# Perceiver layer on one core: one of two six-tile sums moved from VectorE to GpSimd, key maxima taken tile by tile

## The chip, the cores and the metric

One Trainium2 chip; the kernel runs on 1 of its cores. Times are device microseconds of one execution; the median of three runs is compared. The profile is of one execution, taken by the hardware profiler. TensorE is PE in it (PEld its weight loads), VectorE DVE, ScalarE ACT, GpSimd POOL, SyncE SP.

## The reference

Eight batch entries of 64 query rows (256 columns each) attend to contexts of 1601 rows, then to themselves, then pass a gated feed-forward layer. The cut reference:

```python
def xattn(Q, K, V, WQ, WK, WV, WO, bO):          # 16 heads of 64
    q = (Q @ WQ).reshape(N, ql, 16, 64); k = (K @ WK).reshape(N, kl, 16, 64); v = (V @ WV).reshape(N, kl, 16, 64)
    compat = jnp.einsum('nqhk,nlhk->nhql', q, k) / math.sqrt(64)
    weights = jax.nn.softmax(compat, axis=3)
    return jnp.einsum('nhqk,nkhv->nqhv', weights, v).reshape(N, ql, 1024) @ WO + bO

x = x + xattn(layernorm(x), ctx, ctx, WQ, WK, WV, WO, bO)        # ctx: (8, 1601, 256)
x = x + self_attention(layernorm(x), q_w, q_b, ..., l_w, l_b)    # softmax over the query axis
x = x + ffn(layernorm(x), w_gate, w_up, w_down)                  # (silu(gate) * up) @ down
```

The change lies in the cross-attention, which takes the first 790 us or so of the span.

## The kernel before

**Tiling.** Keys are not projected: a query is multiplied by WK (`qp`), so that scores are products of `qp` with the transposed context, and values are products of the weights with the context itself, multiplied by WV afterwards. All of these operands are split into a high fp32r part and a low part (the remainder), and each product is three matmuls. A *group* `g` is one batch entry `b = g // 4` and two of its eight pairs of heads, `u = g % 4`: 256 columns (`QW`), and 32 groups in all. The 1601 keys of an entry are 13 *tiles*: twelve of 128 and one of 65 (`JR`). Two tiles lie in one of seven PSUM *banks* (`s_bank(i)`), the last bank holding tile 12 alone.

**The pipeline.** TensorE runs `s_phase(g)`, the scores of group g (78 matmuls), and then `a_phase(g - 1)`, the values of the group before (two halves of 39). Between the scores stand: transposes of context *units* (two tiles each, `ct_units(g)`: two units in groups u = 2 and 3 for the next entry, three in u = 0 for the last tiles of its own, none in u = 1), `sums(g - 2)` and `by_wv(g - 2)`. Scores of tile 8 wait for the last unit of the group (`ct_ready`). Behind the first twelve value matmuls come `max_transposes(g)` (L1050), which wait for all maxima (`run_max`), and after twelve more `max_broadcast(g)` (L1057).

**One group's softmax.** VectorE keeps a running maximum over the tiles of a bank as TensorE fills it: `maxima(g, i)` works on both tiles of a bank (512 columns) into `m2` for banks 0 to 4, joins the two halves of `m2` after bank 4 (L750, both operands in SBUF), and takes tiles 10, 11 and 12 singly. The maximum over partitions goes by transposes; ScalarE copies the broadcast to `mb` (L514). Then per bank: VectorE subtracts `mb` into `pf` (`shift`, L770), ScalarE takes the exponential twice, into the high part `pr` and in place into `pf` (`exps`, L522 and L523), and GpSimd makes the low part (`low_part`, L412). The sum over the keys is made from `pf`: `part_sum(g, 0)` and `part_sum(g, 1)` reduce six tiles each on VectorE (L760) into `sum2`; GpSimd's `add_up(g)` adds tile 12 and the two halves into `psum_c` (L418, L420), which `sums(g)` multiplies by ones on TensorE.

**What sets the order.** Each engine runs its instructions in the order written, and semaphores join them. VectorE in group g: bank 0's maximum, `heads(g - 2)` (a reciprocal, L775, and a product), the low half of the first unit (`ct_split_lo`, L729), bank 1, `part_sum(g - 1, 1)`, the low half of the second unit, bank 2, the third unit, the other banks, `max_over_keys`, seven shifts, `part_sum(g, 0)`. In the group u = 0 GpSimd also splits the next context's rows into parts (`split_hi`, `split_lo`, L397 and L407) ahead of and behind its low parts. ScalarE in group g: `ot_copy(g - 2)`, the last two exps of the group before, the high halves of the units (`ct_split_hi`, L510), `mb`, five exps. The first shift of a group waits for the whole sum of the group before (`sum_ready`), since it overwrites `pf`. VectorE adds a bias row to `xs` in group 30 (L829).

Of the kernel before, what the change touches and what calls it, by code (L numbers as in the profile page):

```python
# [8 lines left out]
ALU = mybir.AluOpType  # L9
ACT = mybir.ActivationFunctionType  # L10
AX = mybir.AxisListType
# [6 lines left out]
def perceiver_layer(nc, x, ctx, WQ, WK, WV, WO, bO, q_w, q_b, k_w, k_b, v_w, v_b, l_w, l_b,  # L18
# [52 lines left out]
    colmax = sb("colmax", [P, 2, 2 * NT])  # L71
    colsum = sb("colsum", [P, 2, 2 * NT])
    colinv = sb("colinv", [P, 2, 2 * NT])
    m2 = sb("m2", [P, 2, QW])
    mq = sb("mq", [P, 2])
    mb = sb("mb", [P, QW])
    rb = sb("rb", [P, P])
    oT = sb("oT", [P, KD, QW])
    sum2 = sb("sum2", [P, 2, QW])
# [73 lines left out]
    with ExitStack() as es:  # L153
# [12 lines left out]
        def sem(name):  # L166
# [23 lines left out]
        shifted, exp_done, lo_done, part_sums, sum_all, sum_ready = (  # L190
            sem("shifted"), sem("exp_done"), sem("lo_done"), sem("part_sums"), sem("sum_all"), sem("sum_ready"))
# [49 lines left out]
        MAX_N = NBK + 2  # L241
# [140 lines left out]
        def _(pool):  # L382
# [32 lines left out]
            def add_up(g):  # L415

                pool.wait_ge(part_sums, 2 * g + 2)
                pool.tensor_tensor(sum2[0:JR, 1, :], sum2[0:JR, 1, :], pf[0:JR, JF, :], ALU.add).then_inc(sum_all, 1)  # L418
                pool.wait_ge(sum_all, g + 1)
                pool.tensor_tensor(psum_c[:, g % 2, :], sum2[:, 0, :], sum2[:, 1, :], ALU.add).then_inc(sum_ready, 1)  # L420
# [53 lines left out]
        def _(act):  # L474
# [87 lines left out]
            def group(g):  # L562
                if g >= 2:
                    ot_copy(g - 2)
                if g:
                    exps(g - 1, 5)
                    exps(g - 1, 6)
                for b, n in ct_units(g):
                    ct_split_hi(b, n)
# [102 lines left out]
        def _(dve):  # L672
# [59 lines left out]
            def maxima(g, i):  # L732

                dve.wait_ge(s_filled, NBK * g + i + 1)
                m = MAX_N * g
                if i == 0:
                    dve.tensor_copy(m2[:], s_bank(0)).then_inc(run_max, 1)
                elif i < NBK - 2:
                    dve.wait_ge(run_max, m + i)
                    dve.tensor_tensor(m2[:], s_bank(i), m2[:], ALU.max).then_inc(run_max, 1)  # L740
                elif i == NBK - 2:
                    for h in range(2):
                        dve.wait_ge(run_max, m + NBK - 1 + h)
                        dve.tensor_tensor(m2[:, 0, :], s_bank(i)[:, h, :], m2[:, 0, :], ALU.max).then_inc(run_max, 1)  # L744
                else:
                    dve.wait_ge(run_max, m + NBK + 1)
                    dve.tensor_tensor(m2[0:JR, 0:1, :], s_bank(i), m2[0:JR, 0:1, :], ALU.max).then_inc(run_max, 1)
                if i == NBK - 3:
                    dve.wait_ge(run_max, m + NBK - 2)
                    dve.tensor_tensor(m2[:, 0, :], m2[:, 0, :], m2[:, 1, :], ALU.max).then_inc(run_max, 1)  # L750
# [6 lines left out]
            def part_sum(g, h):  # L757

                dve.wait_ge(exp_done, NBK * g + 3 * h + 3)
                dve.tensor_reduce(sum2[:, h, :], pf[:, 6 * h:6 * h + 6, :].rearrange("p j n -> p n j"), AX.X, ALU.add  # L760
                                  ).then_inc(part_sums, 1)

            def shift(g, i):

                if i == 0:
                    dve.wait_ge(mb_ready, g + 1)
                    if g:
                        dve.wait_ge(sum_ready, g)
# [37 lines left out]
            def group(g):  # L806
                if g:
                    units = ct_units(g)
                    maxima(g, 0)
# [5 lines left out]
                    part_sum(g - 1, 1)  # L815
# [23 lines left out]
                part_sum(g, 0)  # L839
# [16 lines left out]
            part_sum(NG - 1, 1)  # L856
# [127 lines left out]
        def _(pe):  # L984
# [62 lines left out]
            def max_transposes(g):  # L1047
                pe.wait_ge(run_max, MAX_N * (g + 1))
# [386 lines left out]
```

## Time and profile before

| what | value |
|---|---|
| median of 3 runs | 916.74 us (910.7 to 919.75) |
| profiled execution | 918.28 us |
| span from first to last instruction | 916.5 us |
| busy: PE / DVE / ACT / POOL | 836.2 / 701.8 / 380.5 / 424.7 us |
| mean granted TensorE clock | 0.987 |

Matmuls are pipelined, so that a busy PE is not PE at its peak. A wait is put down to the instruction that released it; an idle engine that is not on the path costs nothing. The granted clock is a share of full speed (2.4 GHz); the other level is 1.2 GHz, so a value between 0.5 and 1 is a stretch with both. Several instructions that follow each other closely stand in one timeline row, with their count at its end.

### The profile page before, as it was taken

The numbers are of one execution on the slowest core, as the hardware profiler recorded it, in microseconds if no ns is written. First come the engines' busy times: TensorE is split into PE (matmuls) and PEld (weight loads), VectorE is DVE, ScalarE is ACT, GpSimd is POOL, SyncE is SP. The second block draws the span as 40 slices with busy tenths as digits, with TensorE's granted clock in tenths as the row PEclk, the third lists the DMA queues.
The fourth block names the chain that finished last, engine by engine and source line by source line (L and its number), as shares of the span: only waits on it lengthen the run. The fifth ranks groups of instructions, "written<-read, shape, count | busy, mean of one in ns | idle before, by whom it ended". The sixth has DMA issues, their size and how long they took to land.

```text
span 916.5 us, 17623 instructions
## 1 busy us (share of the span) xinstructions
PE 836.2 (91%) x7322; PEld 808.3 (88%) x7322; DVE 701.8 (77%) x992; ACT 380.5 (42%) x774; POOL 424.7 (46%) x360
## 2 busy tenths in 40 slices
PE   7999988999899989998999989999998989999878
PEld 6899988998899889988998989898998989988778
DVE  5887777777778677778777687878777887688885
ACT  4544443443333343344444433444444324265542
POOL 4344456444643484448444664465445967250000
PEclk9999999999999999999999999999999999999999
DMA  8100001000200010001000020002100004040000
GB/s 261 73 2 1 1 1 72 2 1 2 72 1 1 2 62 11 1 2 45 30 1 1 1 72 1 1 2 73 46 30 1 1 1 138 17 134 1 2 1 24
DMA packets 14767, 27.36 MB, mean 30 GB/s; under 512 B 2776, under 2 KB 12768, under 8 KB 13664
## 3 DMA queue, kind: packets, MB, share of 16 engines
q1 hardware_dynamic: 14400, 25.97, 8.4%
q8 instruction: 58, 0.95, 0.4%
q10 hardware_dynamic: 288, 0.26, 0.1%
q14 instruction: 21, 0.17, 0.1%
HBM read 25.71 MB, written 0.52 MB: 29 GB/s over the span
## 4 chain that ended last, share of the span: by engine, by line
PE 54%; DVE 27%; ACT 10%; issue 9%; DMA 0%; SPq 0%; DVEq 0%; ACTq 0%
PE ps L1091 23%; PE ps L1042 17%; PE ps L988 6%; DVE sum L760 6%; ACT pr L522 4%; DVE m L740 4%; ACT pf L523 3%; DVE rb L775 2%; DVE ctxA L729 2%; DVE m L750 2%; PE ps L1034 2%; DVE heads L906 1%; DVE ctxB L729 1%; ACT ctxs L531 1%; DVE m L744 1%
## 5 line engine op out<-in xcount | busy, mean ns | idle before, releaser
L412 POOL TENSOR_TENSOR pr<-pf,pr 128x512 fp32r<-128x512 f32 (+1 forms) x224 | 264.7, 1223 | 224.1 <-ACT pf L523 224.1
L1091 PE MATMUL ps<-pr,ctxs 128*128 128x256 f32 (+1 forms) x2496 | 326.6, 288 | 0.3 <-DVE q L719 0.3
L1091 PEld LDWEIGHTS ps<-pr,ctxs 128*128 128x128 f32 (+1 forms) x2496 | 310.7, 194 | 2.3 <-DVE q L719 0.6
L760 DVE TENSOR_REDUCE sum<-pf 128x256 f32<-128x1536 f32 x64 | 189.9, 2968 | 30.8 <-ACT pf L523 30.8
L1042 PE MATMUL ps<-qp,ctxA 128*128 128x256 f32 x1536 | 209.1, 287 | 0.0
L1042 PEld LDWEIGHTS ps<-qp,ctxA 128*128 128x128 f32 x1536 | 191.0, 190 | 2.2
L770 DVE TENSOR_TENSOR pf<-ps,mb 128x512 f32<-128x512 f32 (+1 forms) x224 | 129.5, 644 | 56.3 <-ACT mb L514 56.3
L522 ACT ACTIVATE pr<-pf 128x512 fp32r<-128x512 f32 (+1 forms) x224 | 132.6, 592 | 70.2 <-PE ps L1091 69.5
L1042 PE MATMUL ps<-qp,ctxB 128*128 128x256 f32 (+1 forms) x960 | 124.1, 287 | 31.7 <-DVE ctxA L729 18.1
L514 ACT ACTIVATE mb<-ps 128x256 f32<-128x256 f32 x32 | 12.3, 385 | 335.8 <-PE ps L1057 335.8
L1042 PEld LDWEIGHTS ps<-qp,ctxB 128*128 128x128 f32 (+1 forms) x960 | 116.9, 182 | 36.0 <-DVE ctxA L729 21.0
L523 ACT ACTIVATE pf<-pf 128x512 f32<-128x512 f32 (+1 forms) x224 | 131.7, 588 | 0.0
L740 DVE TENSOR_TENSOR m<-ps,m 128x512 f32<-128x512 f32 x128 | 87.7, 685 | 21.2 <-PE ps L1042 17.6
L407 POOL TENSOR_TENSOR ctxs<-raw,ctxs 128x1536 fp32r<-128x1536 f32 (+1 forms) x32 | 63.7, 2026 | 0.6
L418 POOL TENSOR_TENSOR sum<-sum,pf 65x256 f32<-65x256 f32 x32 | 23.4, 730 | 68.0 <-DVE sum L760 68.0
L397 POOL CAST ctxs<-raw 128x1536 fp32r<-128x1536 f32 (+1 forms) x18 | 15.3, 880 | 76.5 <-PE ps L1091 65.2
L744 DVE TENSOR_TENSOR m<-ps,m 128x256 f32<-128x256 f32 x64 | 27.2, 425 | 10.4 <-PE ps L1042 8.3
L775 DVE RECIPROCAL rb<-ps 128x128 f32<-128x128 f32 x32 | 30.4, 951 | 2.9 <-PE ps L1064 2.9
L754 DVE TENSOR_REDUCE mq<-ps 128x2 f32<-128x256 f32 x32 | 13.6, 425 | 24.9 <-PE ps L1050 24.9
L724 DVE TENSOR_TENSOR qp<-ps,qp 128x512 fp32r<-128x512 f32 x32 | 20.6, 686 | 14.1 <-ACT qp L506 14.1
L1023 PE MATMUL ps<-ident,raw 128*128 128x128 f32 (+1 forms) x208 | 30.9, 269 | 0.0
L988 PE MATMUL ps<-xnT,wp 128*128 128x256 f32 x192 | 28.8, 292 | 2.3 <-DVE wp L846 0.8
(107 smaller groups left out, 845.1 us busy)
## 6 DMA issues: line engine op xcount, KB each, us to landing
raw<-in_ctx_dram SPq DMA_DIRECT2D x8, 1536.0 KB
WKs<-in_L_xattn_WK_dram SPq DMA_DIRECT2D x4, 256.0 KB, 7.3
WQs<-in_L_xattn_WQ_dram SPq DMA_DIRECT2D x4, 256.0 KB, 7.5
WVs<-in_L_xattn_WV_dram SPq DMA_DIRECT2D x1, 1024.0 KB, 11.3
WOs<-in_L_xattn_WO_dram SPq DMA_DIRECT2D x1, 1024.0 KB, 5.5
nat<-in_L_attn_q_w_dram SPq DMA_DIRECT2D x1, 1024.0 KB, 5.9
nat<-in_L_attn_k_w_dram SPq DMA_DIRECT2D x1, 1024.0 KB, 9.8
nat<-in_L_attn_v_w_dram SPq DMA_DIRECT2D x1, 1024.0 KB, 11.9
```

What stands on the lines that cost most here:

```text
L407: ins = pool.tensor_tensor(dst, src, ctxs_part(k, 0, last)[0].bitcast(F32), ALU.subtract)
L412: pool.tensor_tensor(pair(pr[:, 1, :, :], i), pair(pf, i), pair(pr[:, 0, :, :], i).bitcast(F32), ALU.subtract).then_inc(lo_done, 1)
L522: act.activation(pair(pr[:, 0, :, :], i), pair(pf, i), ACT.Exp, scale=SCALE)
L523: act.activation(pair(pf, i), pair(pf, i), ACT.Exp, scale=SCALE).then_inc(exp_done, 1)
L740: dve.tensor_tensor(m2[:], s_bank(i), m2[:], ALU.max).then_inc(run_max, 1)
L744: dve.tensor_tensor(m2[:, 0, :], s_bank(i)[:, h, :], m2[:, 0, :], ALU.max).then_inc(run_max, 1)
L760: dve.tensor_reduce(sum2[:, h, :], pf[:, 6 * h:6 * h + 6, :].rearrange("p j n -> p n j"), AX.X, ALU.add).then_inc(part_sums, 1)
L770: dve.tensor_tensor(pair(pf, i), s_bank(i), mb[0:rows, :].unsqueeze(1).broadcast_to([rows, w, QW]), ALU.subtract).then_inc(shifted, 1)
L775: dve.reciprocal(rb[:], ps[:, SMB, 0:P]).then_inc(rb_ready, 1)
L988: ins = pe.matmul(out, left(a, k), right(c, k), start=(k == 0 and a + c == 0), stop=(k == n - 1 and a == 1))
L1042: ins = pe.matmul(ps[0:keys(j), j // 2, (j % 2) * QW:(j % 2 + 1) * QW], ctxT(b, c, j)[:, k, :], qp[:, qp_slot(g), a, k, :], start=(r == 0) ...
L1091: ins = pe.matmul(ps[:, OB, k * QW:(k + 1) * QW], ctxs[0:r, j, c, k * P:(k + 1) * P], pr[0:r, a, j, :], start=(j == 0 and a + c == 0), sto ...
```

## The change

VectorE sums tiles 0 to 5 of a group in one instruction (`first_sum`), at the start of the next group, into `sum_a`. GpSimd adds the other seven tiles: tiles 6 to 9 and 10, 11 in two additions of 512 columns into `sum_b`, then tile 12, then the two halves, then `sum_a`, each waiting for the one before. The maximum is kept in one half, `m1`, and taken tile by tile, 13 instructions of 256 columns out of PSUM; the joining is gone. A shift of banks 0 to 2 waits for the low part of that bank in the group before, that of bank 3 for GpSimd's third addition, and no shift waits for the whole sum. ScalarE evicts the first transposed unit of a group ahead of the last two exps of the group before. Small tiles of the later self-attention now share memory with `mb`. The diff without declarations:

```diff
@@ add_up (GpSimd)
-                pool.wait_ge(part_sums, 2 * g + 2)
-                pool.tensor_tensor(sum2[0:JR, 1, :], sum2[0:JR, 1, :], pf[0:JR, JF, :], ALU.add).then_inc(sum_all, 1)
-                pool.wait_ge(sum_all, g + 1)
-                pool.tensor_tensor(psum_c[:, g % 2, :], sum2[:, 0, :], sum2[:, 1, :], ALU.add).then_inc(sum_ready, 1)
+                n = 4 * g
+                if g:
+                    pool.wait_ge(sum_ready, g)
+                pool.tensor_tensor(sum_b[:], pair(pf, 3), pair(pf, 4), ALU.add).then_inc(sum_step, 1)
+                pool.wait_ge(sum_step, n + 1)
+                pool.tensor_tensor(sum_b[:], sum_b[:], pair(pf, 5), ALU.add).then_inc(sum_step, 1)
+                pool.wait_ge(sum_step, n + 2)
+                pool.tensor_tensor(sum_b[0:JR, 0, :], sum_b[0:JR, 0, :], pf[0:JR, JF, :], ALU.add).then_inc(sum_step, 1)
+                pool.wait_ge(sum_step, n + 3)
+                pool.tensor_tensor(sum_c[:], sum_b[:, 0, :], sum_b[:, 1, :], ALU.add).then_inc(sum_step, 1)
+                pool.wait_ge(sum_step, n + 4)
+                pool.wait_ge(sum_first, g + 1)
+                pool.tensor_tensor(psum_c[:, g % 2, :], sum_c[:], sum_a[:], ALU.add).then_inc(sum_ready, 1)
@@ group (ScalarE)
+                units = ct_units(g)
+                for b, n in units[:1]:
+                    ct_split_hi(b, n)
                 if g:
                     exps(g - 1, 5)
                     exps(g - 1, 6)
-                for b, n in ct_units(g):
+                for b, n in units[1:]:
                     ct_split_hi(b, n)
@@ maxima (VectorE)
                 dve.wait_ge(s_filled, NBK * g + i + 1)
...
+                for j in range(2 * i, min(2 * i + 2, NJ)):
+                    r = keys(j)
+                    if j == 0:
+                        dve.tensor_copy(m1[:], s_bank(i)[:, 0, :]).then_inc(run_max, 1)
+                    else:
+                        dve.wait_ge(run_max, NJ * g + j)
+                        dve.tensor_tensor(m1[0:r, :], s_bank(i)[:, j % 2, :], m1[0:r, :], ALU.max).then_inc(run_max, 1)
@@ first_sum in place of part_sum (VectorE)
+                dve.wait_ge(exp_done, NBK * g + SUM_TILES // 2)
+                if g:
+                    dve.wait_ge(sum_ready, g)
+                dve.tensor_reduce(sum_a[:], pf[:, 0:SUM_TILES, :].rearrange("p j n -> p n j"), AX.X, ALU.add
+                                  ).then_inc(sum_first, 1)
@@ shift (VectorE)
                 if i == 0:
                     dve.wait_ge(mb_ready, g + 1)
-                    if g:
-                        dve.wait_ge(sum_ready, g)
+                if i < SUM_TILES // 2 and g:
+                    dve.wait_ge(lo_done, NBK * (g - 1) + i + 1)
+                elif i == SUM_TILES // 2 and g:
+                    dve.wait_ge(sum_step, 4 * g - 1)
@@ group (VectorE)
                     units = ct_units(g)
+                    first_sum(g - 1)
                     maxima(g, 0)
...
                     maxima(g, 1)
-                    part_sum(g - 1, 1)
...
-                part_sum(g, 0)
@@ behind the last group (VectorE)
-            part_sum(NG - 1, 1)
+            first_sum(NG - 1)
```

## Rows read from the trace of the kernel before

**Rows 1.** Waits, whole span: who waited for whom, us in total, times, longest.
```profile
PE ps L1042 <- DVE ctxA L729: 18.1, 14, 1.3
...
PE ps L1050 <- DVE m L747: 15.0, 11, 2.7
...
PE ps L1042 <- DVE ctxB L729: 13.5, 7, 1.9
...
PE ps L1076 <- ACT oT L536: 7.0, 7, 1.1
...
PE ps L1057 <- DVE mq L754: 3.5, 1, 3.5
```

**Rows 2.** Timeline, u = 0 group (last row: u = 2): start, us, instruction [idle before].
```profile
299.86 3.03 DVE L760 TENSOR_REDUCE sum<-pf 128x256 f32<-128x1536 f32 x1 [1.41 <-ACT pf L523]
...
303.46 0.96 DVE L775 RECIPROCAL rb<-ps 128x128 f32<-128x128 f32 x1
...
305.86 2.88 DVE L760 TENSOR_REDUCE sum<-pf 128x256 f32<-128x1536 f32 x1
305.97 0.60 ACT L510 ACTIVATE ctxB<-ps 128x512 fp32r<-128x512 f32 x1 [1.45 <-PE ps L1023]
...
306.58 1.67 PE L1042 MATMUL ps<-qp,ctxA 128*128 128x256 f32 x12
...
308.66 0.68 DVE L729 TENSOR_TENSOR ctxB<-ps,ctxB 128x512 fp32r<-128x512 f32 x1
...
310.19 5.33 PE L1042 MATMUL ps<-qp,ctxB 128*128 128x256 f32 x30 [1.94 <-DVE ctxB L729]
...
357.47 3.81 PE L1042 MATMUL ps<-qp,ctxB 128*128 128x256 f32 x30 [1.30 <-DVE ctxA L729]
```

**Rows 3.** Timeline, the u = 1 group behind it.
```profile
334.62 4.10 POOL L407 TENSOR_TENSOR ctxs<-raw,ctxs 128x1536 fp32r<-128x1536 f32 x2
336.35 2.06 DVE L750 TENSOR_TENSOR m<-m 128x256 f32<-128x256 f32 x1
...
336.77 1.58 PE L1091 MATMUL ps<-pr,ctxs 128*128 128x256 f32 x12
338.51 0.88 DVE L744 TENSOR_TENSOR m<-ps,m 128x256 f32<-128x256 f32 x2
...
339.50 0.42 DVE L747 TENSOR_TENSOR m<-ps,m 65x256 f32<-65x256 f32 x1
...
339.98 0.44 PE L1050 MATMUL ps<-ident,m 128*128 128x128 f32 x2 [1.63 <-DVE m L747]
```

**Rows 4.** Source view of L750 and L740: duration ns min/median/max.
```profile
L750 DVE TENSOR_TENSOR m<-m x32: 424/426/3145, 30.5 to 763.4; 128x256 f32<-128x256 f32 x32
...
L740 DVE TENSOR_TENSOR m<-ps,m x128: 667/683/693, 25.9 to 762.6; 128x512 f32<-128x512 f32 x128
```

**Rows 5.** Windows: busy us of PE, PEld, DVE, ACT, POOL; then PEclk, DMA, GB/s.
```profile
312.00:316.00 4.00, 4.00 (x25) 4.00 (x24) 2.32 (x5) 0.00 (x0) 0.00 (x0) 0.64 0.00 0
```

**Rows 6.** Groups by line and form: count, busy us, mean ns, idle before.
```profile
L412 POOL TENSOR_TENSOR pr<-pf,pr 128x512 fp32r<-128x512 f32 x192 | 242.5, 1302 | 224.1 <-ACT pf L523 224.1
...
L760 DVE TENSOR_REDUCE sum<-pf 128x256 f32<-128x1536 f32 x64 | 189.9, 2968 | 30.8 <-ACT pf L523 30.8
```

**Rows 7.** Timeline, GpSimd and the shifts in the u = 1 group.
```profile
326.42 8.24 POOL L412 TENSOR_TENSOR pr<-pf,pr 128x512 fp32r<-128x512 f32 x7
...
338.69 0.72 POOL L418 TENSOR_TENSOR sum<-sum,pf 65x256 f32<-65x256 f32 x1
...
342.52 4.01 DVE L770 TENSOR_TENSOR pf<-ps,mb 128x512 f32<-128x512 f32 x7 [1.64 <-ACT mb L514]
...
345.90 6.30 POOL L412 TENSOR_TENSOR pr<-pf,pr 128x512 fp32r<-128x512 f32 x5 [5.70 <-ACT pf L523]
```

**Rows 8.** Timeline, group 30: bias additions and the broadcast behind them.
```profile
739.71 5.08 DVE L829 TENSOR_TENSOR xs<-xs,bo_row 128x256 f32<-128x256 f32 x4
...
745.18 0.69 PE L1057 MATMUL ps<-ident,mq 128*128 128x128 f32 x2 [3.48 <-DVE mq L754]
```

More of the change, by code:

```diff
@@ L70, in perceiver_layer @@
     warm = sb("warm", [P, 8])
[L71 to L74, printed above, removed]
+    m1 = sb("m1", [P, QW])
     mq = sb("mq", [P, 2])
+    mb_at = place[0]
     mb = sb("mb", [P, QW])
+    colmax, colsum, colinv = (sb(name, [P, 2, 2 * NT], at=mb_at + n * 16 * NT)
+                              for n, name in enumerate(("colmax", "colsum", "colinv")))
     rb = sb("rb", [P, P])
     oT = sb("oT", [P, KD, QW])
-    sum2 = sb("sum2", [P, 2, QW])
+    sum_a = sb("sum_a", [P, QW])
+    sum_b = sb("sum_b", [P, 2, QW])
+    sum_c = sb("sum_c", [P, QW])
     psum_c = sb("psum_c", [P, 2, QW])
@@ L189, in perceiver_layer @@
             sem("s_filled"), sem("run_max"), sem("mx_filled"), sem("mq_ready"), sem("bc_filled"), sem("mb_ready"))
-        shifted, exp_done, lo_done, part_sums, sum_all, sum_ready = (
-            sem("shifted"), sem("exp_done"), sem("lo_done"), sem("part_sums"), sem("sum_all"), sem("sum_ready"))
+        shifted, exp_done, lo_done, sum_first, sum_step, sum_ready = (
+            sem("shifted"), sem("exp_done"), sem("lo_done"), sem("sum_first"), sem("sum_step"), sem("sum_ready"))
         av_half, av_done, ot_copied, sm_filled, rb_ready, wv_filled, heads_done = (
@@ L239, in qk_dst @@
             return qp[:, s0:s1 + 1:s1 - s0, part, :, :].rearrange("p b k (t e q) -> p (k t) e b q", t=2, e=2)[:, :, e, :, :]
-        MAX_N = NBK + 2
+        SUM_TILES = 6
         def keys(j):
@@ L734, in maxima @@
                 dve.wait_ge(s_filled, NBK * g + i + 1)
[L735 to L750, printed above, removed]
+                for j in range(2 * i, min(2 * i + 2, NJ)):
[5 more added lines that the diff above has]
+                        dve.tensor_tensor(m1[0:r, :], s_bank(i)[:, j % 2, :], m1[0:r, :], ALU.max).then_inc(run_max, 1)
             def max_over_keys(g):
@@ L755, in max_over_keys, with first_sum @@
                                   ).then_inc(mq_ready, 1)
[L757 to L761, printed above, removed]
+            def first_sum(g):
+                dve.wait_ge(exp_done, NBK * g + SUM_TILES // 2)
[3 more added lines that the diff above has]
+                                  ).then_inc(sum_first, 1)
             def shift(g, i):
@@ L1047, in max_transposes @@
             def max_transposes(g):
-                pe.wait_ge(run_max, MAX_N * (g + 1))
+                pe.wait_ge(run_max, NJ * (g + 1))
                 for h in range(2):
-                    ins = pe.transpose(ps[:, WVB, QW + h * P:QW + (h + 1) * P], m2[:, 0, h * P:(h + 1) * P], ident[:])
+                    ins = pe.transpose(ps[:, WVB, QW + h * P:QW + (h + 1) * P], m1[:, h * P:(h + 1) * P], ident[:])
                 ins.then_inc(mx_filled, 1)
```

## The prediction

> **What bounds the kernel now.** I read the waits of TensorE first, because in a pipeline of 32 groups only time in which TensorE stands still can be won by moving work between the other engines. Of its stalls in the attention, five lines carry nearly all [rows 1]: scores that wait for a low half of the transposed context (18.1 us in 14 stalls, and 13.5 us in 7), transposes of the maxima that wait for VectorE's last maximum (15.0 us in 11), products with WV that wait for ScalarE (7.0 us in 7), and one broadcast (3.5 us). Sum 57.1 us. Four groups of 64 queries make a batch entry; I call them u = 0 to 3. The 14 stalls are those of u = 2 and 3, the 7 on ctxB those of u = 0, and 7 of the 11 on the maxima, the long ones, those of u = 1.
>
> Second, the timeline of a u = 0 group, for what VectorE does ahead of the stall [rows 2]. TensorE ends the scores of key tiles 0 to 7 at 306.58 + 1.67 = 308.25 us and stands until 310.19. VectorE reduced six tiles at 299.86 (part_sum, half 0), took bank 0, made the reciprocal, and at 305.86, ahead of the low half of the second unit, reduced six more (part_sum, half 1, 2.88 us). ScalarE had evicted that unit at 305.97 + 0.60 = 306.57, so the low half could have run 2.1 us sooner than 308.66. The second reduction is the direct cause of all 21 stalls of this kind.
>
> Third, the same for u = 1, where no units are split [rows 3]. VectorE's joining of the two running maxima (L750) lasts 2.06 us at 336.35, while GpSimd runs L407 from 334.62 for 4.10 us. Alone it takes 0.42: its median is 0.426 and its longest 3.145 us [rows 4]. Everything behind it is late, and TensorE waits 1.63 us. L740 does the same arithmetic with one operand in PSUM and stayed between 0.667 and 0.693 us in all 128 cases [rows 4]. So it is not VectorE's speed but a wait of an instruction with both operands in SBUF for GpSimd.
>
> Fourth, the granted clock. After a stall of 1.94 us the stretch from 312 to 316 us had 0.64, a mixture of the 1.2 and the 2.4 GHz level; the 30 score matmuls behind this stall took 5.33 us, and 3.81 us behind a stall of 1.30 us in a u = 2 group [rows 2, 5]. The difference is 1.5 us. Six stretches of the attention show such a fall, one of them behind the broadcast; the other five follow stalls of 1.8 us and more on ctxB or on the maxima.
>
> **The change part by part.**
>
> *One six-tile sum on VectorE instead of two.* The remaining one (first_sum) stands where part_sum half 0 ended before, waits for the same three exps, and costs the same: 2.97 us [rows 6]. The other falls out of the middle of the scores: 2.97 us of VectorE in each of 32 groups, on the path in 21.
>
> *Maxima tile by tile.* Before, five instructions of 512 columns at 0.68, one joining of 0.42 (or up to 3.15) and three of 256 columns. Two chained ones of 256 took 0.88 [rows 3, 4]. After it is 13 of 256 columns: from 338.51 to 339.50 are two with their hand-overs, so 0.5 each and 13 x 0.5 = 6.5 us, against 5 x 0.68 + 0.42 + 3 x 0.5 = 5.3 us before. VectorE loses at most 1.2 us per group, and no instruction of the attention's inner loop is left on it with both operands in SBUF; the bias additions of group 30 still are.
>
> Put into the u = 0 group [rows 2]: first_sum ends at 302.9; two maxima (0.9 to 1.0) to 303.8; the reciprocal (0.96) and the product for heads (0.3 by my estimate) to 305.1; the first low half (0.68) to 305.7; two maxima to 306.6, when ScalarE has just delivered; the second low half to 307.3; two maxima to 308.2; the small third low half (estimate 0.3) to 308.5. TensorE arrives at 308.25. Of 1.94 us about 0.3 stay: 13.5 - 7 x 0.3 = 11.4 us gained. For u = 2 and 3 the second low half is the last that is needed, and it is done 0.9 us before TensorE arrives, so all 18.1 us go. What is late next there is nothing: two maxima take at most 1.0 us, and TensorE needs 1.67 us for the 12 matmuls of a bank [rows 2].
>
> For u = 1 [rows 3]: with L750 gone VectorE follows TensorE bank by bank; the last tile, 0.42 us, ends some 0.5 us after its scores, and the transposes of the maxima come behind 12 value matmuls (1.58 us). That leaves 1.1 us of cover: 14.5 of 15.0 us are won, as I leave 0.5 for the first group, which has no value matmuls in that place.
>
> *GpSimd takes seven tiles.* Two additions of 512 columns, then one of 65 x 256 and two of 256. The first kind is not in the trace; the nearest is L412, the same engine, shape and two SBUF inputs at 1.302 us [rows 6]. The lower bound is its pitch, 8.24 us for six of 512 and one small one [rows 7], some 1.25; the upper end, since the output is another tile, twice 1.30. I take 1.30, for shape and operands are the same. The sum is 2 x 1.3 + 3 x 0.75 = 4.9 us against 1.5, so 3.4 us more per group. The work that hides it is the wait for the next exps. The tightest place is u = 1, where L407 runs ahead of the sums: they start at 338.69, so the third addition, which ends the reading of pf, ends at 338.69 + 3.4 = 342.1, and the last at 343.6 [rows 7]. The shifts began at 342.52 with the stall of 1.63; without it they begin at 340.9 at a pitch of 0.6, so bank 3 is wanted at 342.7. Cover 0.6 us; and the exps reach bank 3 only after those of bank 0, which end as the next low parts begin, at 345.90 and without the stall at 344.3, so 1.6 us more. GpSimd itself is wanted at 344.3 and free at 343.6: cover 0.7 us. Price if the cover goes: 1 us per us late, in 7 groups.
>
> The Trainium skill (GPSIMD Engine Reference, 4.1 Engine selection) speaks against this part: elementwise work with two inputs belongs on VectorE, GpSimd being about half as fast. Weighed by the rows, 3.4 us more on GpSimd stand against the 2.97 us that VectorE is spared, so by engine time alone the change loses 0.4 us per group, some 13 us in all; by TensorE's waits it costs nothing while GpSimd has its idle time.
>
> *Shifts wait bank by bank.* Banks 0 to 2 wait for the low part of the group before, which ended some 8 us earlier in u = 1 (326.42 + 8.24 against 342.52, [rows 7]). Nothing is gained by it: mb is the last to come in every group. Behind a waiting shift stand the later shifts and the exps; covered as above.
>
> *First transposed unit evicted ahead of two exps on ScalarE.* The low half that needs it comes behind the reciprocal and heads on VectorE in any case; two exps are some 0.6 us later, and GpSimd wants them in turn, 1.3 us apart. Zero both ways.
>
> *Group 30's bias additions.* Four take 5.08 us at 739.71 beside GpSimd, and TensorE waits 3.48 us for the maxima's broadcast [rows 8]. They begin up to a microsecond sooner, as VectorE's maxima end sooner: I take 0.7 us, from bounds of 0 and 1.5, and the fall of the clock behind it stays.
>
> *Clock.* Five falls of 1.5 us lose the stall ahead of them: 7.5 us.
>
> **The sum.** 18.1 + 11.4 + 14.5 + 0.7 + 7.5 = 52.2 us. The profiled execution took 918.28 us (span 916.5), so 866.1: 866 us. That execution stands 1.5 us above the median of 916.74; runs from 910.7 to 919.75 would fit a differing number of clock falls, of which the changed kernel should have few.
>
> **The rivals.** *GpSimd becomes late in the u = 0 and 1 pair.* For it: it runs without a pause from 326.42 to 339.4 there [rows 7]. Against it: the cover above and the known pitch. If the big additions take twice 1.30, pf is free 2.6 us later and the low parts begin 1.9 us past their cover: 7 x 2 = 14, so 880 us. The GPSIMD page of the Trainium skill, cited above, points this way.
>
> *The stall on the maxima stays.* If a chain of 13 dependent steps lags the scores in u = 1 by as much as L750 did, some 13 of the 15.0 us and three falls of the clock stay: 866 + 13 + 4.5 = 883 us. Against it: at most 1.0 us per bank against 1.67.
>
> *Slower: GpSimd holds VectorE up in the new maxima.* One mechanism: what befell L750 befalls every instruction that reads m1 or pf from SBUF while GpSimd adds. GpSimd now adds for 4.9 us in the middle of the maxima; VectorE's cover to the transposes is 1.1 us, so TensorE would lose 3.8 us in 31 groups, 118 us: some 984 us. It decides against the change from 2.8 us of delay per group (1.1, and the 52.2 / 31 = 1.7 us that a group gains). Against it: L740 and its spread [rows 4], during L407 too. The Trainium skill (SBUF — State Buffer, Who interferes with whom) says the same: a VectorE instruction with at most one SBUF input does not contend with GpSimd, one with two does, and this trace agrees (0.667 to 0.693 us, against up to 3.145 us).
>
> *More is won.* If the waits for ScalarE (7.0 us) shrink as well: 858 us. Nothing in the diff touches the order ahead of them.
>
> **How the numbers follow.** Forecast 0.70; GpSimd late 0.08; maxima stall stays 0.10; more won 0.07; slower by the lock 0.03; something that eats the whole gain 0.02. The range from 856 to 886 us takes in the cases from 858 to 883 with a little beside them. About 1% is what runs of this kernel can tell from no change (they spread over 9 us). Faster by over 1% has all cases but the last two, and I keep something for a wait that I do not see: 0.93, within 1% 0.03, slower 0.04.
>
> **What would show it.** In the profile of the changed kernel: no wait of L1042 for ctxA, a remnant of about 2 us for ctxB; no group of TensorE transposes waiting for maxima above 0.5 us but in the first groups; every maximum between 0.41 and 0.43 us whatever GpSimd does; GpSimd's additions of 512 columns at 1.3 us, busy time up by about 107 us; the waits for oT still 7 us; one fall of the clock in the attention. Wrong would be shifts waiting for GpSimd, maxima of over 1 us, or low parts that keep the values waiting.

## The result and the profile after

The changed kernel takes 854.64 us (median of 4 runs, 853.49 to 855.03), the kernel before 915.88 us (4 runs, 910.7 to 919.75): a ratio of 0.933, 95% interval 0.9285 to 0.9381. The forecast was 866.0 us with a range from 856 to 886. The direction came as forecast, and the stalls went for the reasons given; the gain was larger than the sum, and the time lies 1.4 us below the lower end of the range. The profiled execution took 854.68 us (span 852.9, mean granted clock 0.998), which is 63.6 us less than the profiled execution before; the sum had 52.2.

Line numbers have moved: scores are L1050 now (L1042 before), transposes of the maxima L1058 (L1050), their broadcast L1065 (L1057), products with WV L1084 (L1076), maxima L755, low halves L743, low parts L414, the large six-tile sum L767, bias additions L838.

The page, part 1, busy us of each engine after, with its share of the span and the number of instructions:

```profile
PE 821.1 (96%) x7322; PEld 798.4 (94%) x7322; DVE 609.9 (72%) x1088; ACT 381.2 (45%) x774; POOL 531.6 (62%) x456
```

VectorE is 91.9 us less busy and GpSimd 106.9 us more (424.7 before; the working had 107).

The waits after, whole span (who waited for whom, us in total, times, longest):

```profile
POOL pr L414 <- ACT pf L534: 141.0, 34, 12.5
...
PEld ps L1084 <- issue: 8.5, 7, 1.4
...
PE ps L1084 <- ACT oT L547: 7.1, 7, 1.2
...
PEld ps L1050 <- DVE ctxB L743: 2.1, 7, 0.3
...
DVE pf L779 <- POOL sum_b L426: 1.2, 2, 0.7
PEld ps L1099 <- POOL pr L414: 1.0, 2, 0.5
...
PE ps L1058 <- DVE m L755: 0.4, 1, 0.4
```

Against [rows 1]: the 14 stalls on ctxA are gone, of the 7 on ctxB a remnant of 0.3 us each stands, one wait for a maximum is left, and the products with WV wait as before. GpSimd still waits 141 us for exps. Two short waits for GpSimd are new: a shift of groups 30 and 31 each waits for its sums, and the values of the last group wait twice for a low part.

The timeline of a u = 1 group after (start, us, instruction, idle before), the counterpart of [rows 3, 7]:

```profile
308.11 3.92 POOL L409 TENSOR_TENSOR ctxs<-raw,ctxs 128x1536 fp32r<-128x1536 f32 x2
308.35 0.88 DVE L755 TENSOR_TENSOR m<-ps,m 128x256 f32<-128x256 f32 x2 [0.53 <-PE ps L1050]
309.76 1.41 DVE L755 TENSOR_TENSOR m<-ps,m 128x256 f32<-128x256 f32 x3 [0.53 <-PE ps L1050]
...
311.69 0.38 PE L1058 MATMUL ps<-ident,m 128*128 128x128 f32 x2
...
311.99 1.29 POOL L422 TENSOR_TENSOR sum_b<-pf 128x512 f32<-128x512 f32 x1
...
314.17 4.00 DVE L779 TENSOR_TENSOR pf<-ps,mb 128x512 f32<-128x512 f32 x7 [1.64 <-ACT mb L525]
...
316.34 0.74 POOL L431 TENSOR_TENSOR psum_c<-sum_c,sum_a 128x256 f32<-128x256 f32 x1
...
317.57 1.31 POOL L414 TENSOR_TENSOR pr<-pf,pr 128x512 fp32r<-128x512 f32 x1 [0.49 <-ACT pf L534]
```

The maxima now run at their usual pace beside L409, with VectorE waiting for TensorE; the transposes at 311.69 start without a wait. GpSimd ends its sums at 317.08 and then stands idle for 0.49 us, where the working had 0.7 us of cover. The source view of L755 (duration ns min/median/max over all 384) says the same of every group:

```profile
L755 DVE TENSOR_TENSOR m<-ps,m x384: 414/425/427, 22.6 to 699.7; 128x256 f32<-128x256 f32 x192
```

In group 30, whose four bias additions had taken 5.08 us [rows 8], the timeline after (from a window that begins at 676 us) has:

```profile
674.92 7.05 POOL L414 TENSOR_TENSOR pr<-pf,pr 128x512 fp32r<-128x512 f32 x5
...
679.95 1.42 DVE L838 TENSOR_TENSOR xs<-xs,bo_row 128x256 f32<-128x256 f32 x4
...
682.21 0.38 PE L1065 MATMUL ps<-ident,mq 128*128 128x128 f32 x2
```

The additions take 1.42 us, and the broadcast waits for nothing. Windows of the attention after (us of PE, PEld, DVE, ACT, POOL; granted clock, DMA share, GB/s):

```profile
200.00:400.00 200.00, 197.01 (x1781) 192.88 (x1780) 141.73 (x244) 87.30 (x174) 142.96 (x123) 1.00 0.06 19
400.00:600.00 200.00, 197.85 (x1790) 193.80 (x1790) 143.44 (x246) 87.18 (x176) 139.44 (x124) 1.00 0.07 25
```

No stretch of the attention has a lower clock any more. One fall is left, in the feed-forward part, where a window from 816 to 820 us has 0.78; the kernel before has one there too (0.69 from 880 to 884 us).

**Where the 63.6 us come from.** I compared the intervals between the starts of successive groups' transposes of the maxima, group by group, in the two traces. What five falls of the clock cost stands in its own row; the sixth, in group 31, is in the row of groups 30 and 31.

| place | forecast | measured |
|---|---|---|
| u = 2, 3: low half of ctxA (14 groups, 1.55 to 1.63 each) | 18.1 | 22.1 |
| u = 0: low half of ctxB (7 groups, 1.81 to 1.84 each) | 11.4 | 12.8 |
| maxima, in u = 1 (1.75 to 1.93; group 5: 2.84) and the first two groups | 13.7 | 16.1 |
| groups 30 and 31 (0.59 and 5.68) | 1.5 | 6.3 |
| five falls of the clock | 7.5 | 7.7 |
| what lies behind the attention | 0 | -1.4 |
| sum | 52.2 | 63.6 |

The forecast's 14.5 us for the maxima are split here, since 0.8 of them belong to groups 30 and 31. Of the 1.4 us lost behind the attention, 1.0 lie at the two late low parts of the last group: matched from the last transposes on, TensorE falls 0.97 us behind the kernel before at these two waits (719.07 and 720.36 us).

### The profile page after: what moved, and what is told of

Its sections match the earlier page's. It is cut to its first block, busy times and chain, and to the rows that moved or that the text cites. A ratio compares the mean times of both kernels' runs of the same rounds, so it can differ in the third digit from the quotient of the medians.

```text
span 852.9 us, 17878 instructions
## 1 busy us (share of the span) xinstructions
PE 821.1 (96%) x7322; PEld 798.4 (94%) x7322; DVE 609.9 (72%) x1088; ACT 381.2 (45%) x774; POOL 531.6 (62%) x456
## 4 chain that ended last, share of the span: by engine, by line
PE 74%; POOL 9%; DVE 7%; ACT 6%; issue 2%; DMA 0%; SPq 0%; ACTq 0%; POOLq 0%; DVEq 0%
PE ps L1050 29%; PE ps L1099 28%; PE ps L996 6%; POOL pr L414 4%; PE ps L1031 3%; ACT pr L533 2%; PE ps L1084 2%; PE ps L1042 2%; DVE heads L914 2%; ACT pf L534 1%; ACT ctxs L542 1%; POOL headsP L444 1%; PE ps L1072 1%; POOL ctxs L409 1%; DVE m L755 1%
## 5 line engine op out<-in xcount | busy, mean ns | idle before, releaser
L414 POOL TENSOR_TENSOR pr<-pf,pr 128x512 fp32r<-128x512 f32 (+1 forms) x224 | 266.6, 1222 | 141.7 <-ACT pf L534 141.0
L1099 PE MATMUL ps<-pr,ctxs 128*128 128x256 f32 (+1 forms) x2496 | 321.7, 285 | 0.6 <-POOL pr L414 0.6
L1099 PEld LDWEIGHTS ps<-pr,ctxs 128*128 128x128 f32 (+1 forms) x2496 | 305.9, 191 | 2.7 <-POOL pr L414 1.0
L1050 PE MATMUL ps<-qp,ctxA 128*128 128x256 f32 x1536 | 209.1, 287 | 0.0
L755 DVE TENSOR_TENSOR m<-ps,m 128x256 f32<-128x256 f32 (+1 forms) x384 | 162.5, 423 | 58.5 <-PE ps L1050 46.7
L1050 PEld LDWEIGHTS ps<-qp,ctxA 128*128 128x128 f32 x1536 | 190.9, 190 | 2.2
L1050 PE MATMUL ps<-qp,ctxB 128*128 128x256 f32 (+1 forms) x960 | 119.4, 281 | 0.7
L767 DVE TENSOR_REDUCE sum_a<-pf 128x256 f32<-128x1536 f32 x32 | 96.7, 3023 | 28.1 <-ACT pf L534 28.1
L1050 PEld LDWEIGHTS ps<-qp,ctxB 128*128 128x128 f32 (+1 forms) x960 | 113.8, 178 | 2.2 <-DVE ctxB L743 2.1
L409 POOL TENSOR_TENSOR ctxs<-raw,ctxs 128x1536 fp32r<-128x1536 f32 (+1 forms) x32 | 62.9, 1989 | 0.6
L424 POOL TENSOR_TENSOR sum_b<-sum_b,pf 128x512 f32<-128x512 f32 x32 | 41.3, 1291 | 2.5
L422 POOL TENSOR_TENSOR sum_b<-pf 128x512 f32<-128x512 f32 x32 | 41.3, 1290 | 0.0
L738 DVE TENSOR_TENSOR qp<-ps,qp 128x512 fp32r<-128x512 f32 x32 | 20.6, 687 | 13.6 <-ACT qp L517 13.6
## 6 DMA issues: line engine op xcount, KB each, us to landing
nat<-in_L_attn_v_w_dram SPq DMA_DIRECT2D x1, 1024.0 KB, 12.1
```

The source lines that it names most:

```text
L409: ins = pool.tensor_tensor(dst, src, ctxs_part(k, 0, last)[0].bitcast(F32), ALU.subtract)
L414: pool.tensor_tensor(pair(pr[:, 1, :, :], i), pair(pf, i), pair(pr[:, 0, :, :], i).bitcast(F32), ALU.subtract).then_inc(lo_done, 1)
L422: pool.tensor_tensor(sum_b[:], pair(pf, 3), pair(pf, 4), ALU.add).then_inc(sum_step, 1)
L755: dve.tensor_tensor(m1[0:r, :], s_bank(i)[:, j % 2, :], m1[0:r, :], ALU.max).then_inc(run_max, 1)
L767: dve.tensor_reduce(sum_a[:], pf[:, 0:SUM_TILES, :].rearrange("p j n -> p n j"), AX.X, ALU.add).then_inc(sum_first, 1)
L1050: ins = pe.matmul(ps[0:keys(j), j // 2, (j % 2) * QW:(j % 2 + 1) * QW], ctxT(b, c, j)[:, k, :], qp[:, qp_slot(g), a, k, :], start=(r == 0) ...
```

## Experiments

All of them compute the whole layer. Ratios are against the kernel before, run beside them. Periods are the intervals between the transposes of the maxima, as above.

**1 to 3: parts of the change in the kernel before.** The first takes the maxima tile by tile, and nothing else:

```diff
-    two tiles per instruction into m2, and the joining L750
+    for j in range(2 * i, min(2 * i + 2, NJ)):
+        dve.tensor_tensor(m2[0:r, 0, :], s_bank(i)[:, j % 2, :], m2[0:r, 0, :], ALU.max)
```

> The kernel before, with nothing changed but the maxima, taken tile by tile (13 instructions of 256 columns, no joining of two halves in SBUF). Theory (the long wait for the maxima in the u = 1 groups is the joining, L750, held up by GpSimd): those seven waits, 13.0 us of TensorE's idle time, go, with the three falls of the clock behind them (4.6 us); VectorE reaches the second low half of the context some 0.5 us later in 21 groups, since part_sum stays in its place, so 21 stalls grow by 0.3 to 0.5 us each (6 to 10 us). Sum 905 to 912 us against 916. Every maximum lasts 0.41 to 0.43 us whatever GpSimd does. Rival (VectorE's own time sets that wait, not GpSimd): the waits stay, and with more VectorE time the kernel is slower, 920 us or more.

Measured: 912.45 us, ratio 1.001 (0.9983 to 1.0038). No gain. Its waits:

```profile
PE ps L1033 <- DVE ctxA L729: 21.2, 14, 1.6
...
PE ps L1033 <- DVE ctxB L729: 16.6, 7, 2.4
```

The periods of u = 1 fall by 1.3 to 1.5 us (group 5: 2.4), and TensorE's waits for maxima shrink from 15.0 to 4.3 us; but the two other stalls grow by 3.1 us each in total, since five instructions of 512 columns have become ten that take longer in all. With falls of the clock set aside, the periods of u = 2 and 3 rise by 0.1 to 0.3, those of u = 0 by 0.4 us, and the groups lose most of what u = 1 wins, some 7 of 11 us. The other 4 us don't show in the median.

The second leaves both sums on VectorE and only moves the one in the middle of the scores behind the low halves:

```diff
                     maxima(g, 1)
-                    part_sum(g - 1, 1)
                     if units: ct_split_lo(*units[1])
                     maxima(g, 2)
                     if len(units) > 2: ct_split_lo(*units[2])
+                    part_sum(g - 1, 1)
```

> The kernel before, with nothing changed but the place of the second six-tile sum on VectorE: behind bank 2's maximum and the group's last low half instead of ahead of the second low half. GpSimd gets no work. Theory (the 21 stalls of the scores are a matter of order): the weight loads' gaps of 21.0 + 15.0 us go but for about 2, with two falls of the clock (3 us); the sum now delays the last maxima, of which the value matmuls ahead of the transposes cover about 1.1 us, so 0.3 to 0.8 us come back in each of 21 groups (6 to 17 us); u = 1 keeps its waits. 885 to 900 us. Rival (the sum has to leave VectorE for anything to be won): the whole 2.97 us less 1.1 us of cover comes back in each group, 915 us or more.

Measured: 900.91 us, ratio 0.9879 (0.9822 to 0.9935). The third has both edits.

> The kernel before with both: maxima tile by tile, and the second six-tile sum behind bank 2 and the last low half. Theory (GpSimd's part is needed because VectorE then has too little room in the scores): the scores' stalls and the u = 1 joining go, but the 13 maxima and the sum end 1.0 to 1.7 us after the transposes want them, in all groups: 31 waits for the maxima, 30 to 45 us together: 888 to 903 us. Rival (order and the lock are the whole story, GpSimd's additions are not needed): within 8 us of the changed kernel's 854.6 us.

Measured: 899.36 us, ratio 0.9858 (0.9811 to 0.9905). In experiment 2 (first two rows) and experiment 3 (last row) the matmuls no longer wait for a low half (in experiment 3 the weight loads keep 0.3 us on ctxB in 7 groups), and in its place:

```profile
PEld ps L1050 <- DVE m L747: 41.4, 32, 1.8
PE ps L1050 <- DVE m L747: 34.9, 32, 1.6
```

```profile
PE ps L1041 <- DVE m L741: 31.7, 32, 1.6
```

So the sum in the middle of the scores was the cause of the 21 stalls, as the forecast said; taking it out of there without taking it off VectorE moves the stall to the maxima, in every group. A u = 2 group of experiment 2 shows it:

```profile
345.57 2.95 DVE L760 TENSOR_REDUCE sum<-pf 128x256 f32<-128x1536 f32 x1
348.44 1.48 DVE L740 TENSOR_TENSOR m<-ps,m 128x512 f32<-128x512 f32 x2
...
352.01 0.44 PE L1050 MATMUL ps<-ident,m 128*128 128x128 f32 x2 [1.20 <-DVE m L747]
```

Of the gain of some 61 us, the place of the sum alone gives 10.5, and 12.1 with the maxima tile by tile; the rest needs the 2.97 us per group to leave VectorE.

**4: the changed kernel with paired maxima and the joining.**

```diff
-    13 maxima of one tile into m1
+    five of two tiles into m2, the joining, three of one tile
```

To make room for `m2`, GpSimd joins its halves in place in `sum_b` and not into `sum_c`.

> The changed kernel with the old maxima: pairs of 512 columns into two halves, joined in SBUF behind bank 4; GpSimd keeps its seven tiles. Theory (an instruction of VectorE with two operands in SBUF waits for GpSimd): the joining is held for 1.5 to 3 us in u = 1 (GpSimd's split of the context) and for up to 1.3 us in the others (its additions of 512 columns); u = 1 gets its waits and some falls of the clock back, 13 to 20 us, the others 0 to 0.5 us each: 868 to 888 us. Rival (taking the maxima tile by tile is worth nothing, the sum's move was all): 854 us or up to 2 us less, as VectorE has less to do.

Measured: 867.4 us, ratio 0.951 (0.946 to 0.956), some 12.8 us above the changed kernel and just under the expected range. The joining's source view, and the timeline of the same u = 1 group as above:

```profile
L764 DVE TENSOR_TENSOR m<-m x32: 424/744/3226, 30.5 to 713.1; 128x256 f32<-128x256 f32 x32
```

```profile
313.55 3.92 POOL L409 TENSOR_TENSOR ctxs<-raw,ctxs 128x1536 fp32r<-128x1536 f32 x2
313.80 0.69 DVE L754 TENSOR_TENSOR m<-ps,m 128x512 f32<-128x512 f32 x1 [0.72 <-PE ps L1059]
314.53 3.23 DVE L764 TENSOR_TENSOR m<-m 128x256 f32<-128x256 f32 x1
317.43 1.45 POOL L422 TENSOR_TENSOR sum_b<-pf 128x512 f32<-128x512 f32 x1
```

The joining, with both operands in SBUF, waits until GpSimd has ended both its instructions at L409 (313.55 + 3.92 = 317.47, joining until 317.76); the maximum just ahead of it, one operand in PSUM, took its usual 0.69 us beside the same L409. TensorE's transposes wait 12.9 us in 10 groups, and the periods of u = 1 rise by 1.2 and 2.2 us alternately, 12.7 us in all; the others rise by nearly nothing but in group 30 (1.2 us) and at one fall of the clock (1.5 us in group 6). The same edit that was worth nothing in the median alone (experiment 1) is worth this much once VectorE has room in the other groups: the parts don't add up one by one.

**5: the changed kernel again**, beside experiments 6 to 8.

> The changed kernel itself, beside the three that follow. 854 to 855 us with a spread of about 2 us, as its only fall of the clock lies in the feed-forward part.

Measured: 854.81 us, ratio 0.9348 (0.9298 to 0.9398).

**6: the first shift waits for the whole sum, as before the change.**

```diff
-                if i < SUM_TILES // 2 and g:
-                    dve.wait_ge(lo_done, NBK * (g - 1) + i + 1)
-                elif i == SUM_TILES // 2 and g:
-                    dve.wait_ge(sum_step, 4 * g - 1)
+                if i == 0 and g:
+                    dve.wait_ge(sum_ready, g)
```

> The changed kernel with the old wait: the first shift of a group waits for the whole sum of the group before, no bank-wise waits. The prediction put the new waits at zero. Theory now (they carry the longer sum on GpSimd): in u = 1 GpSimd's last addition ends at 317.1 us of the changed kernel's trace where the first shift stood at 314.2, so shifts come 2.9 us and exps 1.4 us later there; the next group's first_sum and low halves are late by the same, of which 0.3 to 0.9 us are covered: 0.5 to 1.1 us in each of 7 groups, and up to 2 us in groups 30 and 31: 858 to 864 us. Rival (the prediction's): mb or GpSimd's cover hides it, under 1 us of difference.

Measured: 865.77 us, ratio 0.9465 (0.9422 to 0.9509): 11.0 us more than the changed kernel, above what was expected. Its waits, and the first of the late sums in the timeline of a u = 1 group:

```profile
DVE pf L777 <- POOL psum_c L431: 29.7, 7, 4.7
```

```profile
316.87 0.39 ACT L525 ACTIVATE mb<-ps 128x256 f32<-128x256 f32 x1 [9.81 <-PE ps L1063]
...
319.49 0.74 POOL L431 TENSOR_TENSOR psum_c<-sum_c,sum_a 128x256 f32<-128x256 f32 x1
```

`mb` is there at 317.26, the sum only at 320.23, and the shifts stand 3 us longer. The periods behind u = 1 rise by 0.9 and 1.4 us alternately, 6.9 us in all, those of groups 30 and 31 by 1.3 and 3.7. The 3.7 us are not the price of the waits alone: in this kernel the four bias additions meet GpSimd's sums, and the broadcast waits for them (source view, and the wait).

```profile
L836 DVE TENSOR_TENSOR xs<-xs,bo_row x4: 868/940/1510, 688.9 to 692.0; 128x256 f32<-128x256 f32 x4
```

```profile
PE ps L1063 <- DVE mq L759: 2.0, 1, 2.0
```

**7: ScalarE's old order** (all units behind the last two exps).

```diff
-                units = ct_units(g)
-                for b, n in units[:1]: ct_split_hi(b, n)
                 exps(g - 1, 5); exps(g - 1, 6)
-                for b, n in units[1:]: ct_split_hi(b, n)
+                for b, n in ct_units(g): ct_split_hi(b, n)
```

> The changed kernel with ScalarE's old order: the first transposed unit is evicted behind the last two exps. The prediction's zero: VectorE wants that unit only behind the reciprocal and heads, 4.5 us into the scores, and in the old order it is there at 4.2. Within 1 us of the changed kernel. Rival: with the sum out of the way VectorE is sooner and waits for ScalarE, 0.2 to 0.5 us in 21 groups, 4 to 10 us slower.

Measured: 854.95 us, ratio 0.9347 (0.9304 to 0.939), every period as in the changed kernel. This part of the change does nothing.

**8: ScalarE copies oT ahead of the next context's split in u = 1.** It goes at the stalls that the change left.

```diff
                 ot_copy(g - 2)
+                if g > 1 and g % NU == 1: split_hi_last(g // NU)
...
-                if g and g % NU == 0: split_hi_last(g // NU)
```

> The changed kernel with ScalarE's copy of the value sums (oT, which the product with WV waits for) ahead of its split of the context's second half in u = 1, instead of behind it. It takes away the last wait of TensorE of any size in the attention: 7.1 us of idle time in 7 stalls, 8.5 us as gaps between weight loads. Theory (a stall costs what the weight loads lose, and a little more): 8.5 to 9 us less, 845.5 to 846.5 us. Rival (it costs what the matmul row shows as idle): 7.1 us less, 847.5 us. Second rival (GpSimd, which waits for this split, or the exps behind it become late): under 4 us less.

Measured: 851.09 us, ratio 0.931 (0.9267 to 0.9354): 3.7 us less, where over 8 were expected. The waits for oT are gone, and the periods of u = 1 are 1.4 and 1.0 us shorter, 8.6 us in all; those waits had been idle matmul time of 1.15 and 0.82 us, and gaps of 1.36 and 1.04 us between the weight loads (8.5 us in the waits after). But the last period is 5.0 us longer. The bias additions and what waits for them, source view and waits:

```profile
L838 DVE TENSOR_TENSOR xs<-xs,bo_row x4: 412/1498/2173, 671.7 to 675.5; 128x256 f32<-128x256 f32 x4
```

```profile
PE ps L1065 <- DVE mq L759: 3.3, 1, 3.3
```

They take 5.35 us beside GpSimd again, as they took 5.08 in [rows 8].

**9: the kernel before with the bias additions behind its last sum.**

```diff
-                    if g == NG - 2:
-                        for i in range(NI): dve.tensor_tensor(xs[:, i, :], xs[:, i, :], bo_row[:], ALU.add)
...
             part_sum(NG - 1, 1)
+            for i in range(NI): dve.tensor_tensor(xs[:, i, :], xs[:, i, :], bo_row[:], ALU.add)
```

> The kernel before, with group 30's four bias additions behind the last sum, where VectorE waits anyway. It measures by itself what the prediction put at 0.7 us. Theory (the broadcast's stall and the fall of the clock behind it are the price of these additions meeting GpSimd's work): group 30 to 31 takes 25.8 us in the trace before and some 20.8 after, 5 us less, in the total 4 to 6 us. Rival (another wait takes its place at the end, where the additions meet GpSimd's last low parts): under 2 us.

Measured: 907.52 us against 911.26, ratio 0.9954 (0.9925 to 0.9984). In the traces the period of group 31 falls by 5.1 us (25.8 to 20.6), and what lies behind grows by 0.2. That is what the collision of group 30 cost before, with the fall of the clock behind it. GpSimd is not idle in the new place: the additions still take 2.51 us there, beside its last sums, but no broadcast waits for them.

**10: experiments 8 and 9 in the changed kernel.** The diff is theirs.

> The changed kernel with ScalarE's copy of oT ahead of its split, as before, and the bias additions of group 30 behind the last sum. The earlier run lost 5.0 us of its gain in group 30, where the additions met GpSimd's splits again. Theory (whether they meet is a matter of phase, and out of the way they cost nothing): 845.5 to 847 us, and group 30 to 31 takes 20.1 us. Rival: the wait moves to the end, 848 us or more.

Measured: 847.38 us, ratio 0.9294 (0.925 to 0.9337), just above the expected range. The last period is back at 20.1 us, 5.0 less than in experiment 8, but in the traces 3.0 us of this are lost behind it: 1.6 at three low parts of the last group that are late, most of the rest at a longer fall of the clock in the feed-forward part. The additions meet GpSimd at the end as well and take 5.78 us:

```profile
L863 DVE TENSOR_TENSOR xs<-xs,bo_row x4: 1479/1510/1516, 703.9 to 708.1; 128x256 f32<-128x256 f32 x4
```

**11: and the third low half of u = 0 ahead of bank 2's maxima.**

```diff
+                    if len(units) > 2: ct_split_lo(*units[2])
                     maxima(g, 2)
-                    if len(units) > 2: ct_split_lo(*units[2])
```

> The kernel of the run beside it, and the third low half of u = 0 ahead of bank 2's maximum. The last wait of the scores, 0.3 us in 7 groups (2.0 us as gaps between weight loads), goes: 2 us less, 843.5 to 845.5 us. Rival (ScalarE delivers that unit only then): under 1 us.

Measured: 844.42 us (844.19 to 845.55), ratio 0.9264 (0.9213 to 0.9315), the best version. The remnant on ctxB is gone, each u = 0 period is 0.36 us shorter (2.5 us in all; the medians differ by 3.0). Its page:

```profile
PE 818.8 (97%) x7322; PEld 798.0 (95%) x7322; DVE 611.0 (73%) x1088; ACT 380.6 (45%) x774; POOL 531.4 (63%) x456
```

**12: VectorE sums four tiles, GpSimd nine.** One more addition of 1.3 us on GpSimd per group, to find where its cover ends.

```diff
-        SUM_TILES = 6
+        SUM_TILES = 4
```

> The changed kernel with four tiles on VectorE and nine on GpSimd: one more addition of 512 columns per group, 1.36 us, for first_sum shorter by 1 us and starting a bank sooner. It moves GpSimd past the cover that the prediction gave it. By the prediction: the u = 1 low parts start 0.7 us late in 7 groups, 5 us in all, less 2 us for the last wait of the scores: 856 to 859 us. Theory now (low parts have several us until the values need them, so only groups 30 and 31 feel it): 853 to 857 us, with waits of the values for low parts of some 1 to 3 us there. Rival (GpSimd is the next bound): over 862 us.

Measured: 858.79 us, ratio 0.9417 (0.9373 to 0.946). This is above the 853 to 857 us expected and inside the 856 to 859 that the prediction's price would give, but by luck: not one period is longer than in the changed kernel, except the last, by 5.0 us, where the bias additions met GpSimd again (three of them late, 5.35 us for the four). Shifts do wait, in 7 groups:

```profile
DVE pf L780 <- POOL sum_b L427: 6.9, 7, 1.4
```

This costs TensorE nothing, and the timeline of u = 1 says why:

```profile
318.91 8.23 POOL L414 TENSOR_TENSOR pr<-pf,pr 128x512 fp32r<-128x512 f32 x7
...
331.69 1.59 PE L1100 MATMUL ps<-pr,ctxs 128*128 128x256 f32 x12
```

The low parts follow GpSimd's sums without a pause and end at 327.14 us, but the values that read them start only at 331.69. So 1.3 us more of GpSimd's time in each group is covered, u = 1 included.

## Where the forecast was right, and where it was too low

Two terms of the sum took the time out of the range: the size of a stall, priced at the idle time of the matmul row (43.2 us forecast in the first three rows of the table, 51.0 measured), and the 0.7 us for group 30's bias additions with the fall of the clock left in place (1.5 us forecast for groups 30 and 31, 6.3 measured).

**The cause of the stalls: right.** The reduction in the middle of the scores caused the 21 stalls on low halves (experiment 2 takes them away by moving nothing else), and the joining those of u = 1 (experiment 4 brings them back).

**The size of a stall: too low.** The sum took each stall at the idle time of TensorE's matmul row. For u = 2 and 3 that was 1.30 us [rows 2]; the periods fell by 1.55 to 1.63. The row of the weight loads before the same matmuls had a longer gap:

```profile
357.47 3.55 PEld L1042 LDWEIGHTS ps<-qp,ctxB 128*128 128x128 f32 x30 [1.50 <-DVE ctxA L729]
```

The waits of the kernel before, which the forecast read, have the weight loads beside the matmuls:

```profile
PEld ps L1042 <- DVE ctxA L729: 21.0, 14, 1.5
...
PEld ps L1050 <- DVE m L747: 17.2, 11, 2.9
...
PEld ps L1042 <- DVE ctxB L729: 15.0, 7, 2.1
...
PEld ps L1057 <- DVE mq L754: 3.7, 1, 3.7
```

Together 56.9 us, where the matmul rows had 18.1 + 15.0 + 13.5 + 3.5 = 50.1. A reason that fits, though no run tests it by itself, is in the rows too: a matmul's record lasts some 0.28 us, but 30 in a row take 3.81 us [rows 2], a pitch of 0.12. The last one ahead of a stall would cover 0.16 us in which the next could have run. With weight loads in the sum, u = 2 and 3 would have given 21.0 of the measured 22.1 us. Experiment 8 repeats it: idle matmul time of 1.15 and 0.82 us, gaps of 1.36 and 1.04 us between weight loads, and 1.4 and 1.0 us given back. The Trainium skill (Perfetto Trace Analysis, Identifying the Most-Contended Engine) says that matmul busy time is no good measure of TensorE's headroom, because pipelined matmuls look smaller in a trace, and names the busy share of weight loads, beside the share of peak arithmetic, in its place. Here the same holds for the stalls, 1.30 against 1.50 us shown and 1.55 to 1.63 given back. Part of what is left lies in the mark: taken between the weight loads of the same transposes, the periods of u = 2 fall by 1.50 to 1.52 us, those of u = 1 by 1.85 to 2.02 (gaps of 1.83 to 2.00), those of u = 3 by 1.55 to 1.58. The last 0.05 to 0.08 us in u = 3 stay open.

**Group 30: the step that was wrong in kind.** The forecast said that the bias additions would begin sooner and still be held, 0.7 us from bounds of 0 and 1.5, and that the fall of the clock behind them stays. In the changed kernel they were not held; GpSimd was. Experiment 9 prices the collision at 5.1 us by the traces, and groups 30 and 31 gave 6.3 us. The upper bound was wrong: the stall of 3.5 us can go whole, with its fall of the clock, so it should have been 5. That it went whole was luck, not the change's doing: in experiments 6, 8 and 12, small edits elsewhere bring 3.7 to 5.0 us of it back. Experiment 12, whose other periods are those of the changed kernel, takes 858.79 us, inside the range; the size of the stalls alone would not have left it. Of the 11.4 us that the sum lacked, 4.8 lie here and 4.0 + 1.4 + 2.4 = 7.8 in the size of the stalls; 0.2 more from the clock and 1.4 us lost behind the attention make up the balance.

**The waits of the shifts: right as put, wrong as read.** "Nothing is gained by it" holds against the kernel before, where `mb` came last. In the changed kernel the sum ends 3 us behind `mb` in u = 1, and without bank by bank waits the change loses 11.0 us (experiment 6), of which 3.7 lie in the last period, where the bias additions met GpSimd. The part gained nothing but carried GpSimd's share.

**GpSimd's cover: right in the u = 0 and 1 pair and larger than said there, wrong at the end.** The additions took 1.29 us as forecast (source view, 1.279 to 1.308 us), and before group 30 no shift and no product of the values waits for GpSimd. The signs of being wrong, shifts that wait for GpSimd and low parts that keep the values waiting, came only behind them: two shifts by 0.5 and 0.7 us, and two low parts of the last group, 1.0 us. The forecast had nothing for the end. Cover of 0.6 to 0.7 us with a price of 1 us per us behind it would have made experiment 12 cost some 4 us in u = 1; it cost nothing in any group but the last, where the bias additions did. The step that failed is the price: low parts that begin late end 4.5 us before the values want them (experiment 12), which the working left out. The rival in which GpSimd becomes late in that pair is refuted to 1.3 us per group beyond the change; where the cover ends wasn't tried.

**The order of ScalarE: zero, as forecast** (experiment 7).

**The other rivals.** The maxima stall did not stay: no chain of 13 steps lagged. The slower case, GpSimd holding up the new maxima, is refuted by L755's 414 to 427 ns in all 384. More won by shrinking waits for oT did not happen: they are 7.1 us, as the forecast had it (and 866 less 7.0 is 859, not the 858 us that it gave this case); experiment 8 shows what they are worth when their own cause is moved.

**Clock: right in size, one fall fewer left.** Five falls gave 7.7 us, and the sixth, behind the broadcast, went with its stall.

## What to carry to other kernels

Size a stall of TensorE by the gap in its weight loads, not by the idle time of the matmul row, and check it against the interval from one group to the next. When a full engine makes another wait, moving work within it mostly moves the wait: of the 50.1 us that TensorE stood still for VectorE, 39.5 stayed in experiment 2 and 36.2 in experiment 3, until 3 us per group left the engine. Where two engines compete for one access, keep both ends, no collision and the full one with its fall of the clock, in the range: the four bias additions took from 1.42 to 6.20 us in these runs (6.20 in experiment 2). Better, put such instructions where little waits for them: in experiment 9 that gave the whole 5 us, in experiment 10 part of it.

## What the runs showed of the hardware

**Who is held when VectorE and GpSimd meet differs from kernel to kernel.** Of VectorE's instructions with two SBUF operands, the four bias additions took 1.42 us in the changed kernel (again in experiments 5 and 7) and in experiment 4, 5.08 us before [rows 8], and 5.35 us in experiments 8 and 12, where they began beside GpSimd's low parts as in the changed kernel. In the changed kernel GpSimd paid; its source view of L414 in the stretch from 674 to 683 us (min/median/max ns):

```profile
L414 POOL TENSOR_TENSOR pr<-pf,pr x6: 1283/1288/2042, 673.7 to 679.9; 128x512 fp32r<-128x512 f32 x5, 65x256 fp32r<-65x256 f32 x1
```

The longest, 2.042 us, is the small low part of 65 x 256, which takes 0.74 us on the mean elsewhere: it was held for nearly all of VectorE's 1.42 us. No low part of the kernel before lasted over 1.33 us. The Trainium skill (SBUF — State Buffer, Who interferes with whom) says that the order of issue, not the form of the operation, decides which of the two blocks. These traces agree that VectorE's form doesn't: the same four additions took 1.42 us with GpSimd late and 5.35 with VectorE late. The order they don't show: in the changed kernel the record of the held low part begins 0.025 us ahead of the first addition, in experiment 4 that of the held sum 0.22 us ahead, and spans on GpSimd are rough. In the four traces with 1.42 us GpSimd's instruction beside the additions was a small one of 65 x 256, in experiments 8 and 12 one of 128 x 512; whether that matters wasn't tried. What sets the outcome in a given kernel stays open: experiment 8 changed only ScalarE's order in the u = 1 groups, not the work of VectorE and GpSimd in group 30, and yet VectorE lost there.

**VectorE's held instruction can wait through more than one of GpSimd's.** In experiment 4 the joining waited 2.8 us, through GpSimd's two instructions at L409.

**The spread of the times goes with the clock.** The kernel before ran between 910.18 us at a mean granted clock of 0.992 and 917.91 at 0.983 beside experiments 5 to 8; the changed kernel, with no fall left in the attention, between 853.49 and 855.03 us at 0.998 to 1.
